# Gathered tokens of units 9 to 28: turned by quarter transfers and VectorE squares, with w1 loaded as channel pairs

**Profile.** How to read it: one execution, slowest core, us unless ns; L and a number is a source line. 1 busy time by engine, 2 the same in 40 slices (tenths; PEclk the granted TensorE clock), 3 DMA queues, 4 the chain that set the end, 5 groups by cost and what they waited for, 6 DMA issues and landing times.

```text
span 1065.6 us, 18745 instructions
## 1 busy us (share of the span) xinstructions
PE 1037.2 (97%) x6942; PEld 920.0 (86%) x6942; DVE 727.4 (68%) x1680; ACT 790.8 (74%) x1238; POOL 459.5 (43%) x422
## 2 busy tenths in 40 slices
PE   7989999999998999999999999999999999999998
PEld 6778888888877888889999999999999999998897
DVE  5688999898977888975445664555555454547646
ACT  4668888888687777787777776777776677777773
POOL 2124423322344444355544445554445554444474
PEclk8999999999999999999999999999999999999999
DMA  8066867533348544556333424545235343266863
GB/s 262 1 139 182 218 175 161 131 69 80 78 121 115 152 124 120 127 140 147 56 52 80 120 41 92 144 95 148 43 81 143 62 115 72 51 200 195 280 177 122
DMA packets 96891, 130.85 MB, mean 123 GB/s; under 512 B 17312, under 2 KB 82464, under 8 KB 95776
## 3 DMA queue, kind: packets, MB, share of 16 engines
q1 hardware_dynamic: 62960, 84.11, 25.3%
q0 software_dynamic: 33024, 44.75, 23.8%
q10 hardware_dynamic: 816, 0.79, 0.2%
HBM read 78.96 MB, written 42.27 MB: 114 GB/s over the span
## 4 chain that ended last, share of the span: by engine, by line
PE 81%; DVE 8%; ACT 6%; issue 4%; DMA 1%; SPq 0%; POOL 0%; DVEq 0%; ACTq 0%; POOLq 0%
PE psum L1970 32%; PE psum L1940 29%; PE psum L1758 8%; PE psum L1866 4%; PE psum L1914 2%; PE psum L1777 2%; PE psum L1888 1%; DVE st L1244 1%; PE psum L431 1%; DVE w_raw L1500 1%; DVE hs L1308 1%; DVE hit L217 1%; DMA ga_col<-in_L_attn_b_ga 1%; DVE x L1320 1%; ACT tx L1081 1%
## 5 line engine op out<-in xcount | busy, mean ns | idle before, releaser
L1970 PE MATMUL psum<-xT,w 128*128 128x512 f32 x1536 | 365.3, 395 | 1.9 <-DVE xT L1537 1.3
L1940 PE MATMUL psum<-w,hidT 128*128 128x256 f32 x3072 | 359.6, 278 | 1.3 <-DVE hidT L1550 1.3
L1940 PEld LDWEIGHTS psum<-w,hidT 128*128 128x128 f32 x3072 | 356.2, 188 | 3.7 <-DVE hidT L1550 1.7
L963 POOL DMA_INDIRECT ffn_rows<-rows_y,idx_cur x120 | 214.5, 1787 | 305.3 <-issue 246.6
L1970 PEld LDWEIGHTS psum<-xT,w 128*128 128x128 f32 x1536 | 284.3, 188 | 63.0 <-DVE xT L1537 1.7
L1550 DVE TENSOR_TENSOR hidT<-hf,hidT 128x512 fp32r<-128x512 f32 x256 | 176.0, 691 | 189.4 <-ACT hidT L1221 189.2
L1217 ACT ACTIVATE hf<-psum 128x512 f32<-128x512 f32 x256 | 152.6, 596 | 75.7 <-PE psum L1970 55.1
L453 POOL DMA_INDIRECT rows_in<-x_rows,idx_cur x128 | 131.6, 1028 | 85.8 <-DVE idx_cur L424 50.1
L1221 ACT ACTIVATE hidT<-hf 128x512 fp32r<-128x512 f32 x256 | 161.8, 632 | 8.1
L1119 ACT ACTIVATE rows_y<-psum,g_cur 128x256 f32<-128x256 f32 x124 | 51.8, 469 | 86.0 <-PE psum L1940 86.0
L413 DVE TENSOR_TENSOR place<-row_id,slot_u 128x1024 bf16<-128x1024 bf16 x64 | 76.3, 1222 | 1.1
(11 more groups left out here) (209 smaller groups left out, 1227.6 us busy)
## 6 DMA issues: line engine op xcount, KB each, us to landing
w_raw<-in_L_ffn_w SPq DMA_DIRECT2D x30, 1024.0 KB, 6.3
x_rows<-x SPq DMA_DIRECT2D x16, 516.0 KB, 3.9
x_buf<-in_L_attn_x SPq DMA_DIRECT2D x16, 512.0 KB, 6.0
ffn_rows<-scratch SPq DMA_DIRECT2D x8, 1024.0 KB, 8.5
x_buf<-bias_bc POOLq DMA_DIRECT2D x16, 512.0 KB, 7.8
scratch<-x_rows SPq DMA_DIRECT2D x12, 512.0 KB, 8.1
out_x<-scratch SPq DMA_DIRECT2D x12, 512.0 KB, 7.6
w_raw<-ffn_rows SPq DMA_DIRECT2D x12, 512.0 KB, 6.3
```

The source lines that it names most:

```text
L963: pool.indirect_dma_start(acc_dram[b], bass.IndirectOffsetOnAxis(ap=idx_cur[u % 4][:, t:t + 1], axis=0), rows_y[u % 2][:, t, :], None, com ...
L1940: ins = pe.matmul(y_tile(u, t), hidT[qs][:, k, t * P:(t + 1) * P], w2_s[n % 2][qm][:, k, :], start=(x_ == 0), stop=(x_ == len(terms) - 1))
L1970: ins = pe.matmul(h_bank(u, m), w1_s[n % 2][qs][:, k, m * P:(m + 1) * P], xT[qm][:, k, :], start=(x_ == 0), stop=(x_ == len(terms) - 1))
```

**Old kernel.**

| what | value |
|---|---|
| span of the profiled execution | 1065.6 us (its own time 1067.38 us) |
| granted TensorE clock, mean | 0.996 |
| TensorE busy | 1037.2 us, 97% |
| VectorE, ScalarE, GpSimd busy | 727.4 us (68%), 790.8 us (74%), 459.5 us (43%) |
| chain that ended last, by engine | PE 81%, DVE 8%, ACT 6%, issue 4%, DMA 1% |
| first layer products (line 1970), all 32 units | 365.3 us |
| second layer products (line 1940), all 32 units | 359.6 us |
| direct DMA queue, software DMA queue, share of 16 engines | 25.3%, 23.8% |

**Task.**

```python
# x: (4, 2048, 256); a first half (norm, gated recurrence) gives x, then:
h = layernorm(x) * (1 + cb) + sb                    # modulation per batch and channel
probs = softmax(h @ gate_w)                         # 8 experts
g, m = top_k(probs.T, 512)                          # 512 tokens for each expert and batch
xin = h[m]                                          # gather: 512 x 256
hid = gelu(xin @ w1)                                # 256 -> 1024
out[m] += g * (hid @ w2)                            # 1024 -> 256, scatter-add
x = x + gb * out
```

**Modification.** For units 9 to 28 (20 units) TensorE no longer turns the rows. SyncE issues 16 transfers for each such unit, each moving a quarter of the partitions (32) and a quarter of the channels (64, so 256 bytes a piece, 4 pieces a partition) of the normalised rows to another partition quarter of a new tile; VectorE then turns 32x32 squares in one instruction, from that tile into xf, at the end of the preceding unit. ScalarE modulates xf in place. With this scheme a partition holds the channels 2p and 2p+1 rather than p and p+128, so w1 is loaded as pairs, the remaining TensorE turns read every second channel, and the modulation columns are exchanged once into that order by eight small transfers. One result buffer of the finishing sums gives its room to the new tile (six buffers become five). SyncE issues a unit's transfers in the order of its program, between the loads and stores.

```diff
-        w1_v = w1.rearrange("e (k p) h -> e p k h", p=P)
+        SQ = 32
+        NQ = P // SQ
+        w1_v = w1.rearrange("e (p k) h -> e p k h", k=KD)
...
+        CROSSED = range(EARLY + 1, NU - 3)
...
-        res_own = [sbf(f"res_t{n}", [P, TT, D])[:] for n in range(2)]
+        res_own = [sbf("res_t0", [P, TT, D])[:]]
+        rows_q = sbf("rows_q", [P, CT, NQ, D // NQ])
...
+                def modulation_by_pairs():
+                    sp.wait_ge(s_kept, 4)
+                    for cols, pairs in ((cb1, cb1_q), (sbc, sbc_q)):
+                        for h in range(KD):
+                            for k in range(KD):
+                                sp.dma_start(pairs[h * P // KD:(h + 1) * P // KD, :, k], cols[k:P:KD, :, h],
+                                             allow_slow_non_contiguous=True).then_inc(f_mod, 16)
+
+                crossed = list(CROSSED)
+
+                def exchange_until(u):
+                    while crossed and crossed[0] - 1 <= u:
+                        v = crossed.pop(0)
+                        sp.wait_ge(f_n, v + 1)
+                        sp.wait_ge(f_T, v)
+                        for g in range(NQ):
+                            for i in range(NQ):
+                                sp.dma_start(rows_q[i * SQ:(i + 1) * SQ, :, g, :],
+                                             rows_in[v % 2][g * SQ:(g + 1) * SQ, :, i * D // NQ:(i + 1) * D // NQ])\
+                                    .then_inc(f_ex, 16)
...
                 for n in range(1, NL):
                     if n >= 2:
+                        exchange_until(SPLIT_IN[n - 1][1] - 1)
                         sp.wait_ge(f_ws, 4 * (n - 1) + 2)
                         sp.dma_start(w1_raw[:], w1_v[LOADS[n]]).then_inc(f_w1, 16)
+                    exchange_until(SPLIT_IN[n - 1][3] - 1)
                     sp.wait_ge(f_ws, 4 * (n - 1) + 4)
                     sp.dma_start(w2_raw[:], w2_v[LOADS[n]]).then_inc(f_w2, 16)
...
+                exchange_until(SPLIT_IN[NL - 1][3] - 1)
                 sp.wait_ge(f_ws, 4 * NL)
                 for k in range(GB, GB + AHEAD_R):
                     load_x1(k)
+                exchange_until(NU)
                 for k in range(GB, GB + AHEAD_A):
                     load_acc(k)
...
                     for k in range(KD):
-                        ins = act.activation(xf[:, k, :], turned_in(u)[:, k, :], ACT.Identity, bias=sbc[:, b, k:k + 1],
-                                             scale=cb1[:, b, k:k + 1])
+                        from_ = xf if u in CROSSED else turned_in(u)
+                        ins = act.activation(xf[:, k, :], from_[:, k, :], ACT.Identity, bias=sbc_q[:, b, k:k + 1],
+                                             scale=cb1_q[:, b, k:k + 1])
...
+                def turn_squares(u):
+
+                    dve.wait_ge(f_ex, 16 * NQ * NQ * (u - CROSSED[0] + 1))
+                    dve.wait_ge(f_x, u)
+                    dve.transpose(xf[:].rearrange("p k (t b) -> p t k b", b=SQ),
+                                  rows_q[:].rearrange("p c g (a k) -> p (c g) k a", k=KD)).then_inc(f_T, 1)
...
+                    if u + 1 in CROSSED:
+                        turn_squares(u + 1)
...
-                            ins = pe.transpose(turned_in(u)[:, k, t * P:(t + 1) * P], rows_in[u % 2][:, t, k * P:(k + 1) * P],
+                            ins = pe.transpose(turned_in(u)[:, k, t * P:(t + 1) * P], rows_in[u % 2][:, t, k:D:KD],
...
-                    if EARLY <= u < NU - 1:
+                    if EARLY <= u < NU - 1 and u + 1 not in CROSSED:
                         turn(u + 1)
```

More of the change, by code:

```diff
@@ L86, in sem @@
             return keep.enter_context(nc.semaphore(name))
-        held = [sem(f"waited_{n}") for n in ("pool", "act", "dve", "sp", "pe")]
+        held = [sem("waited_pool")]
         psum = [keep.enter_context(nc.psum_tensor(f"psum{n}", [P, 2, 512], F32)) for n in range(4)]
@@ L369, in adaln_kernel @@
         rows_in = [sbk("rows_in0", [P, CT, RW])]
-        sbk("apart_rows", [P, 24])
+        cb1_q = sbk("cb1_q", [P, B, KD])
+        sbc_q = sbk("sbc_q", [P, B, KD])
+        sbk("apart_rows", [P, 8])
         rows_in.append(sbk("rows_in1", [P, CT, RW]))
@@ L384, in adaln_kernel @@
         f_T = sem("rows_turned")
+        f_ex = sem("row_quarters_exchanged")
+        f_mod = sem("modulation_by_pairs")
         f_add = [sem(f"rows_added{b}") for b in range(B)]
@@ L793, in _ @@
                         sp.dma_start(w2_raw[:], w2_v[0]).then_inc(f_first, 16)
+                    if s == 4:
+                        modulation_by_pairs()
                     if 3 <= s < 3 + ZEROS:
@@ L1099, in turned_rows @@
                     act.wait_ge(f_T, u + 1)
+                    if u == 0:
+                        act.wait_ge(f_mod, 16 * 2 * KD * KD)
                     if u >= 1:
```

**Outcome.** Slower: a run takes 4.8% more time than it did.

The changed kernel takes 1119.22 us (median of 4 runs, 1117.79 to 1121.85) against 1067.35 us before (now the median of 4 runs): a ratio of 1.0479, interval 1.0464 to 1.0493. It is slower by 51.9 us. The profiled execution has a span of 1120.0 us.

The account below looks back on a forecast made before the run. The prediction took TensorE to bound the kernel (97% busy, 81% of the chain). From 1067.6 us it took 17.4 for the removed transposes and added 1 for late transfers, giving 1051 us, range 1046 to 1074.

Parts of the forecast that it names:

- Taking out the turns gives TensorE 0.87 us a unit, 17.4 us in all: On TensorE, removing eight transposes in each of 20 units returns about 0.87 us a unit, 17.4 us, at most 20.6.
- A square turn takes about 1.3 us: On VectorE, a square turn behind the last hidden subtraction takes about 1.3 us, estimated from a 1.23 us subtraction.
- The sixteen issues are 6 us, at 0.38 us each: Behind the weight issue, a unit's sixteen transfer issues take 0.38 us each, 6 us.
- A small packet takes 84 ns, 2048 of them 11 us: On the direct queue, a packet takes 84 ns; 2048 small ones take 11 us on 16 engines, probably less.
- Landing near 744 to 748, 11 to 15 us after the weight issue: Transfers start behind the weight issue at 732.86 and land near 744 to 748, about when VectorE comes to them.
- TensorE wants the low part at the end of the second layer, so 4 us of slack remain: Low part moves to about 753; TensorE wants it after the second layer, about 757, leaving some 4 us.
- In the few units with store and loads ahead I give back 1 us: In few units, store and loads of sums ahead make transfers some us late; 1 us in all given back.
- The other side: squares over 4 us late, VectorE stalls in order, TensorE waits 2 us in 14 units, 1078 us: 256-byte packets queue behind weights, gathers, scatters; TensorE loses 28 us against 17.4 gained, 1078 us; chance of slower 0.25.

**Why the prediction was wrong.**

The prediction was 1051 us, range 1046 to 1074, with 0.69 on faster. Measured: 1119.22 us against 1067.35, 4.8% slower. The main cause is that the quarter transfers came late, held up by SyncE's other issues and by their own sixteen. VectorE waited for them, and since it works in order, what it makes next was late too: the place masks, which mark each chosen token's place in the list of unit u+2 and which TensorE's list product needs ahead of the first layer. TensorE waited for them 49.8 us in 19 waits, and lost 13.8 us more in first layers at a granted clock below full after such waits. With the transfers made for one unit only the kernel took 1068.1 us; so they are 51 us of the loss.

- *Taking out the turns gives TensorE 0.87 us a unit, 17.4 us in all.* Right. Undisturbed steps went from 23.27 to 22.41 us.
- *A square turn takes about 1.3 us.* Right: 1.24 us.
- *The sixteen issues are 6 us, at 0.38 us each.* Too small. An issue took 0.60 us in the median, and sixteen took 10.4 to 13.6 us, 0.65 to 0.85 each with gaps and in traffic. The row it was taken from was one load over all 128 partitions. With four issues for the same bytes the kernel took 1098.3 us, so the count was worth 21 us.
- *A small packet takes 84 ns, 2048 of them 11 us.* Too large. From the two pages the direct queue's packets went from 62960 to 109296 and its busy time (share of 16 engines) from 25.3% of 1065.6 us to 28.8% of 1120.0: about 18 ns for each added packet, an estimate, or 2.3 us a unit.
- *Landing near 744 to 748, 11 to 15 us after the weight issue.* The length came out in steps with a weight load alone, 13.4 us (730.00 to 743.44), but by luck: the issues were priced at half and the packets at over four times, and it was the issues (11.7 us) that set it. The place in the step did not come out. The forecast was 9 to 13 us after the first layer starts (734.57); measured was 14.3 us (729.18 to 743.44), as the weight issue itself, which waits for VectorE, came 0.8 us after that start where it had come 1.7 us ahead of it. Behind the weights, a store and two loads it was 15.9 us from the first quarter's issue alone, and 15.1 us even with four issues. The Trainium skill has on "DMA: Bandwidth & Descriptors", in "Queues, rings and completion order", that an engine consumes its descriptors in ring order, so that by this rule small quarters wait for the megabytes issued ahead; the trace agrees, with those 15.1 us.
- *TensorE wants the low part at the end of the second layer, so 4 us of slack remain.* This step failed: it measured the slack to the wrong deadline. The arithmetic is right: with the transfers out of the way the low part was ready nearly 4 us ahead. But in program order TensorE does the list product first, and its masks come 3.0 us after the low part on VectorE (669.33 to 672.34), 5.4 us where VectorE finishes a sum of the output in between (682.77 to 688.17). So the slack was under 1 us, and negative in the steps with a finished sum, where the kernel before had 1.2 us between masks (756.21) and list product (757.43). With the transfers out of the way TensorE still waited 12.1 us for the masks and the 17.4 us were eaten: 1068.1 us. With the list product moved later as well, 1058.6 us.
- *In the few units with store and loads ahead I give back 1 us.* This term failed by most. The six long steps took 30.2 to 32.5 us instead of 22.4 (24.3 in the last), 52 us more together. With the transfers issued ahead of the loads and nothing else altered the kernel took 1090.1 us, 29 less; with the list product later as well, 1066.8 us.
- *The other side: squares over 4 us late, VectorE stalls in order, TensorE waits 2 us in 14 units, 1078 us.* The mechanism happened, with the masks in the place of the low part. The price was wrong: 8 to 10 us in five of the six long steps, one step in three, rather than 2 us in two of three, and no term for the clock.

"VectorE: DVE Perf Modes" of the Trainium skill, in "The three transpose paths", says that VectorE transposes only 32x32 blocks, not a full 128x128 square. No run here tries another size. In this kernel the squares themselves took 24.9 us of VectorE for 20 units, and the trade was settled by the 51 us that the transfers around them cost.

What stays open: the split of the 51 us between issue time and queueing is not clean, as four issues returned 21 us and issuing first 29 us, and the two overlap. Other queues for the quarters were not tried, nor were weight loads moved in time. With the transfers made once, the waits (12.1 us against 1.4) and three first layers of 12.84 us for 11.25 explain about 15 of the 17.4 us; the rest is not placed.

**What to carry to other kernels.**

When work leaves the bounding engine, find the first instruction of that engine that waits on the engine that takes it over, in program order, and measure the slack to that one; the operand that changed may not be it. For a transfer put into an existing queue, count every issue, and take what stands ahead of it in the worst step, not in the median one. Here moving two things in program order, the quarters ahead of the loads and the list behind the masks, gave back all 52 us of the loss and no more.

**What the runs showed of the hardware that was not expected.**

- An issue of a 32-partition transfer of 128 pieces of 256 bytes took SyncE 0.60 us in the median, more than the 0.34 to 0.39 us of the 1 MB weight loads in the same kernel. With the quarters ahead of them the weight issues took 0.59 us, so here the length of the same issue depended on what stood before it. Issues with four times as many pieces, over all 128 partitions, took 0.67 us in the median and up to 5.1 us with loads ahead.
- In ten microseconds of near idleness of TensorE the granted clock was 0.64, and in the six busy ones after them 0.76; in a step whose wait was 0.23 us (the first layer at 751.89 us) it stayed full. In this kernel the waits thus cost over a quarter more than their length: 13.8 us beside 49.8. The loss did not follow the length of a wait. With the transfers made once, three steps waited 1.3 us each before the first layer: those at 688.44 and 757.28 us took 11.25 us, that at 826.11 took 12.84, with a granted clock of 0.71 in its first 5.9 us.
